# The second group norm's products, root and scale moved half an image to an image later in each engine's order, and the scaled copies in pairs

**Profile.** How to read it: one execution, slowest core, us unless ns; L and a number is a source line. 1 busy time by engine, 2 the same in 40 slices (tenths; PEclk the granted TensorE clock), 3 DMA queues, 4 the chain that set the end, 5 groups by cost and what they waited for, 6 DMA issues and landing times.

```text
span 1979.0 us, 82050 instructions
## 1 busy us (share of the span) xinstructions
PE 1626.2 (82%) x33524; PEld 1208.9 (61%) x33524; DVE 1518.3 (77%) x3567; ACT 1017.6 (51%) x2487; POOL 1316.5 (67%) x1480
## 2 busy tenths in 40 slices
PE   4778898903888888988988888889889888888886
PEld 2444454501776766766766767767667666666674
DVE  6987766604888878888888888888888887888864
ACT  3434656542555555555555555555555555555543
POOL 2263535474778777777777777777777777777753
PEclk9899999955556555556565655555655666555555
DMA  6077698963457566666665665665666665656554
GB/s 239 1 39 60 99 85 69 81 165 46 61 69 80 67 71 75 71 74 71 72 77 69 74 76 66 75 78 68 74 73 73 74 73 68 77 66 75 66 60 49
DMA packets 1650519, 148.82 MB, mean 75 GB/s; under 512 B 1630176, under 2 KB 1643744, under 8 KB 1650144
## 3 DMA queue, kind: packets, MB, share of 16 engines
q1 hardware_dynamic: 1390640, 117.87, 51.1%
q10 hardware_dynamic: 259504, 25.70, 10.8%
HBM read 40.71 MB, written 38.54 MB: 40 GB/s over the span
## 4 chain that ended last, share of the span: by engine, by line
SPq 23%; PE 17%; DVE 16%; DMA 9%; issue 8%; ACT 3%; DVEq 0%; POOL 0%; ACTq 0%; POOLq 0%
SPq L479 16%; DMA kqk<-work 8%; SPq L495 6%; PE p_kt L1641 6%; PE p_x L1685 4%; DVE work L1315 2%; DVE work L1282 2%; DVE work L1306 2%; PE p_m L1670 2%; DVE work L1375 1%; PE p_x L1676 1%; DMA late<-work 1%; DVE zs L1362 1%; DVE m L1369 1%; DVE work L1397 1%
## 5 line engine op out<-in xcount | busy, mean ns | idle before, releaser
L816 ACT ACTIVATE work<-p_kt 128x512 f16<-128x512 f32 x196 | 148.2, 756 | 215.3 <-PE p_kt L1641 215.2
L1641 PEld LDWEIGHTS p_kt<-fold,kqk 128*128 128x128 f16 x6272 | 184.9, 104 | 98.4 <-ACT work L816 47.2
L1641 PE MATMUL p_kt<-fold,kqk 128*128 128x16 f16 x6272 | 201.1, 175 | 53.0 <-DMA kqk<-work 43.6
L1614 PE MATMUL p_j<-wa,work 128*128 128x512 f16 x196 | 119.5, 610 | 148.0 <-DVE work L1282 103.0
L626 POOL TENSOR_TENSOR work<-work,rope_s 128x256 f32<-128x256 f32 x196 | 160.9, 841 | 85.5 <-DVE work L1282 85.5
L597 POOL TENSOR_TENSOR work<-work,g 128x256 f32<-128x256 f32 x98 | 71.7, 732 | 206.0 <-DVE work L1353 203.2
L1544 PE MATMUL p_j<-work 128*128 128x392 f16 x864 | 158.5, 344 | 30.7 <-POOL work L540 18.3
L1315 DVE TENSOR_TENSOR work<-work 128x256 f16<-128x256 f32 x196 | 162.0, 880 | 15.8 <-ACT work L803 15.8
L1685 PEld LDWEIGHTS p_y<-w,late 128*128 128x128 f16 x4704 | 146.6, 104 | 19.6 <-issue 9.7
L1685 PEld LDWEIGHTS p_x<-w,late 128*128 128x128 f16 x4704 | 148.9, 105 | 12.3
L1614 PEld LDWEIGHTS p_j<-wa,work 128*128 128x128 f16 x196 | 24.9, 127 | 208.3 <-issue 177.4
(11 more groups left out here) (174 smaller groups left out, 4438.5 us busy)
## 6 DMA issues: line engine op xcount, KB each, us to landing
kqk<-work SPq DMA_DIRECT2D x392, 64.0 KB, 4.7
late<-work SPq DMA_DIRECT2D x392, 64.0 KB, 3.7
late<-work SPq DMA_DIRECT2D x392, 32.0 KB, 2.5
out_y<-work ACTq DMA_DIRECT2D x49, 256.0 KB, 6.8
x_scratch<-late SPq DMA_DIRECT2D x24, 392.0 KB, 11.7
xs_scratch<-work SPq DMA_DIRECT2D x24, 392.0 KB, 6.5
work<-x_scratch ACTq DMA_DIRECT2D x49, 192.0 KB, 3.7
work<-xs_scratch SPq DMA_DIRECT2D x48, 192.0 KB, 2.9
```

Of the source, the lines that this page charges most:

```text
L816: return act.activation(kqt16[:, o, g:g + GP, :, :, :].rearrange("p g h t a -> p g a (h t)"), p_kt[:, :].rearrange("p (g a n) -> p g a n", ...
L1614: pe.matmul(p_j[k][:, 0:4 * C], tokens(s, k, 0), wa16[:, :], start=True, stop=False, skip_group_check=True)
L1641: mm = pe.matmul(p_kt[:, at:at + CS], part_of(g + k, h, a), fold16[:, :], start=True, stop=True)
```

**Old kernel.**

| what | value |
|---|---|
| time, median of 3 runs (lowest to highest) | 1983.95 us (1970.23 to 1985.82) |
| the profiled execution: its own time, its span | 1980.83 us, 1979.0 us |
| busy over the span: PE, DVE, ACT, POOL | 82%, 77%, 51%, 67% |
| stretch 200 to 250 us (convolution): PE, DVE, ACT, POOL busy | 42.37, 38.95, 28.53, 23.94 us; granted clock 0.97 |
| stretch 500 to 600 us (scan): PE, DVE, ACT, POOL busy | 86.88, 83.82, 54.10, 77.23 us; granted clock 0.56 |
| half an image on TensorE, 27 matmuls | 4.75 us as a rule, 6.29 us at 151.49 us and 6.31 us at 240.21 us |
| last matmul of the convolution's group norm starts | 397.65 us |

**Reference program.**

```python
def _gn(v, G=32, eps=1e-05):
    g = v.reshape(B_, G, C_ // G, H_, W_)
    m = jnp.mean(g, axis=(2, 3, 4), keepdims=True)
    s = jnp.var(g, axis=(2, 3, 4), keepdims=True)
    return ((g - m) / jnp.sqrt(s + eps)).reshape(v.shape)

def _L0_conv_ref(x, weight, bias, mask_weight, filter, padding):
    mask = _get_mask(x, mask_weight, filter)     # from each channel's centre of mass
    x_relu = jnp.maximum(x * mask, 0.0)
    out = lax.conv_general_dilated(x_relu, weight, ...)
    return out + bias.reshape(1, -1, 1, 1)

x = x + _L0_conv_ref(_gn(x), ...)
x = x + _L1_conv_ref(_gn(x), ...)
```

**Change tried.** For the second group norm of a finished group, TensorE's mean product goes from between the halves of image i = 1 to behind its second half, and the variance product from there to between the halves of image i = 2. VectorE's squares go from ahead of the additions of image i = 1 to its end, and the inverse and shift to between the additions of image i = 2. ScalarE's root goes to the start of turn i = 2. The scaled copies start one turn later: one in turns 3 and 4, two in each of turns 5, 6 and 7, where they were one in turns 2 to 5 and two in turns 6 and 7. GpSimd's low parts and the stores go by the same list. No operation is added or left out.

```diff
         def scaled_at(b):
 
-            q, i = (b - 2) // GB - 1, (b - 2) % GB
-            if q < 0 or i > 5:
+            q, i = (b - 3) // GB - 1, (b - 3) % GB
+            if q < 0 or i > 4:
                 return []
-            return [GB * q + k for k in ([i] if i < 4 else [4 + 2 * (i - 4), 5 + 2 * (i - 4)])]
+            return [GB * q + k for k in ([i] if i < 2 else [2 * i - 2, 2 * i - 1])]
...
 # ScalarE, turn b
                 i, q = b % GB, b // GB
+                if i == 2 and q > 0:
+                    gn_root(2 * q + 1, GB * (q - 1), GB)
                 if b + 3 < B:
...
                 if i == 4 and q < NG - 1:
                     gn_root(2 * q + 2, GB * (q + 1), GB)
-                if i == 1 and q > 0:
-                    gn_root(2 * q + 1, GB * (q - 1), GB)
                 if b + 2 < B:
                     relu(b + 2)
...
 # VectorE, image b
                 if turn:
                     gn_centre(2 * q + 2, GB * (q + 1), GB)
-                if second_turn:
-                    gn_centre(2 * q + 1, GB * (q - 1), GB)
                 add_conv(b, 0)
+                if i == 2 and q > 0:
+                    gn_scale(2 * q + 1, GB * (q - 1), GB)
                 if ahead:
                     stats_image(d)
                 add_conv(b, 1)
...
                 if second_turn:
-                    gn_scale(2 * q + 1, GB * (q - 1), GB)
+                    gn_centre(2 * q + 1, GB * (q - 1), GB)
...
 # TensorE, image b
-                if second_turn:
-                    pe.wait_ge(ev_v.sem, ev_v.count("aggr", GB * q - 1))
-                    gn_mean(2 * q + 1, GB * (q - 1), GB)
+                if i == 2 and q > 0:
+                    gn_var(2 * q + 1, GB * (q - 1), GB)
                 conv_half(b, 1)
...
                 if second_turn:
-                    gn_var(2 * q + 1, GB * (q - 1), GB)
+                    pe.wait_ge(ev_v.sem, ev_v.count("aggr", GB * q - 1))
+                    gn_mean(2 * q + 1, GB * (q - 1), GB)
```

**Effect.** About level: a run takes 0.44% less time than it did.

| what | before | after |
|---|---|---|
| time, median (lowest to highest), 20 runs of each | 1977.08 us (1970.23 to 1991.45) | 1968.01 us (1959.0 to 1978.18) |
| ratio, 95% interval | | 0.9956 (0.9938 to 0.9975) |
| span of the profiled execution | 1979.0 us | 1964.9 us |
| last matmul of the convolution's group norm starts | 397.65 us | 388.80 us |
| first projection of the scan starts | 413.07 us | 403.86 us |

The change makes the kernel faster by 0.44% by the ratio, which is 8.7 us of 1977; the two medians lie 9.1 us apart. A ratio and its interval are estimated from all the single runs, and need not be the quotient of two medians.

A forecast was written before the change was run, and what follows sets the result against it. It took TensorE to set the convolution stage's pace, with stops waiting for VectorE at the group norm. About 9 us gained less about 4 for the copies left 5 to 6: 1983.95 - 6, about 1978 us, between 1966 and 1991.

The forecast's parts named there:

- the first mechanism: Group norm products, images 9, 17, 25: TensorE does one more half (4.6 us) ahead of each, while VectorE is no earlier.
- the path to the end: From convolution stage to scan: the scan starts when the stage ends and moves up by the same 5 to 6 us.
- the price of the copies: ScalarE's third pair of scaled copies delays statistics at images 17 and 25, taking back perhaps 2 us each, about 4.
- the three gains at the norms: Second group norm, images 9, 17 and 25: about 3 us gained at each, 9 us in all.
- TensorE waits at the norm for what VectorE brings no sooner, so one half ahead shortens the wait: Mean's product, images 9, 17, 25: waits of 13.14, 5.02, 6.89 us could fall to about 8.5, 0.4, 2.3.
- About 3 us for each of the three: Norms at images 9, 17, 25: gain left after the variance's product comes later, 9 us in all.
- The six waits: TensorE's waits for mean and variance at images 9, 17, 25: 13.14 + 2.50, 5.02 + 2.61, 6.89 + 0.52 us.
- The scan behind the stage, which starts when it ends: After the convolution stage: the scan moves up by the 5 to 6 us that remain of the stage's gain.
- A third pair takes back perhaps 2 us in each: ScalarE's copies ahead of images 17 and 25: a third pair makes VectorE's statistics later, about 4 us in all.
- The variance's product comes some 1.5 us later: Images 9, 17, 25: VectorE makes the squares after both additions, about 0.5 us each, delaying the product on the clock.
- The strongest way to the other side: Third pair delays all three groups by 3.66 us; TensorE gains nothing at the stops: 1983.95 + 11, about 1995 us.

**Why the prediction was right, and where it was not.**

The prediction said 1978 us, 6 us less than the 1983.95 known then; the kernel went from 1977.08 to 1968.01 us, 9.1 us less (ratio 0.9956). Of the 10 us between 1978 and 1968.01, 6.9 lie in the starting value, a median of three runs. The direction and the first mechanism were right; the path to the end, the price of the copies, two of the three gains at the norms and one missing gain were not. These errors nearly cancel, so that the sum came near is in part luck.

**The main cause.** The load that starts the scan stands behind sixteen stores of the third group on SyncE's transfer queue, and these start earlier. The third group's images are put on the queue earlier (from 195.0 to 187.3 us behind the start of image 9, means of two executions of each kernel), because the images up to 24 pass with shorter stops. From there to the scan's first projection the time was the same, 84.1 to 84.4 us, in seven of eight profiled executions. Of these 7.7 us, 5.5 come from the two norms at images 9 and 17, 2.8 from the stretches around images 12 and 20, and 0.6 is lost between. Alone, the new order brought 3.1 us to the start of the scan and the new list of copies 4.5, each in one execution.

**TensorE waits at the norm for what VectorE brings no sooner, so one half ahead shortens the wait: right.** The mean's product at image 9 kept its place in time (151.04 and 150.96 us) and its wait fell from 13.14 to 8.54 us, as said. With the order changed alone, the scan started 3.1 us sooner and the kernel took 0.9986 of the time before (0.9972 to 1.0000). Part of the gain at the norms was lost again there: with the old list ScalarE's third copy waited 6.69 us for a store to land (4.83 us before), and the stretch from image 21 to 25 took 2.0 us longer.

**"About 3 us for each of the three": right in size for the first, not for the others.** The six waits fell from 30.7 to 21.1 us, close to the 9 us of the prediction. But from image 9 to 11 TensorE gained 3.8 us (mean of two executions), from 17 to 19 it gained 1.65, and from 25 to 27 only 0.75 (28.62 to 27.87). The prediction counted the waits and left out what stands beside them: the half behind the mean's product now waits 0.9 to 1.1 us for VectorE's addition at images 9 and 17, and that half took 6.0 to 7.4 us, where the prediction had 6.3.

**"The scan behind the stage, which starts when it ends": this step failed.** The scan does not start when TensorE ends the stage, but when the store queue has worked off sixteen transfers: eight that are issued back to back in 37 us, and eight of scaled copies, which pass through two buffers in about 40 us. With the squares put back ahead of the additions TensorE ended the stage 4.8 us sooner (383.99 against 388.80 us), the scan started 1.2 us sooner (402.62 against 403.86 us), and the time was 0.9954 of before, the same as with the change as it is. So what the norm at image 25 gains, which the prediction counted as the third of its three times 3 us, is worth next to nothing at the end.

**"A third pair takes back perhaps 2 us in each": this step failed in its sign.** The third pair did cost VectorE 3.2 us of waiting, but little of it reached TensorE: with the whole change the stretch from image 13 to 17 took 0.6 us longer and that from 21 to 25 no longer than before. The new list of copies, put alone into the kernel before, started the scan 4.5 us sooner, with the stop at image 17 at 5.50 us instead of 5.02; its time alone, 0.9980 of before (0.9954 to 1.0006), is not clear of noise. What the prediction left out is that the list also takes the copy out of ScalarE's turn 2, two turns ahead of the first group norm's own products in images 12 and 20. In each kernel whose copies start in turn 2, the two stretches around images 12 and 20 (from 11 to 13, from 19 to 21) took 22.1 to 23.2 us, in each whose copies start in turn 3, 20.8 to 20.9 us. With the copies started early again in the changed kernel, the scan came 2.5 us later and the ratio was 0.9970 (0.9952 to 0.9988). That the next images are then normalised sooner is the likely reason, but it was only argued.

**"The variance's product comes some 1.5 us later": right at two of the three.** Counted from the mean's product it came 1.6 us later at images 9 and 17, and 2.7 at image 25. There one of the squares, 0.17 us long in the kernel before, took 1.17 us beside GpSimd's mask sum, in every kernel that has the squares behind the additions. With the squares back ahead of the additions the product came 2.0 us sooner at image 25, but only 0.3 us at images 9 and 17, where the same square now met GpSimd and took 1.19 us.

**The strongest way to the other side,** that the third pair delays all three groups by 3.66 us and the kernel takes 1995 us, did not arise: no kernel with three pairs had a longer median than the kernel before.

What stays open: how much of the 4.5 us of the new list is the later start and how much the pairing. With the new order and an early start, three pairs brought the scan 2.0 us sooner than two (274.06 against 276.07 us from image 9), but two executions of the same kernel differ by about 1.5 us in this stage, and neither 0.9970 and 0.9986 for these two nor 0.9970 and 0.9961 for the early and the late start are clearly apart. A kernel without the store queue's limit was not tried: neither more buffers for the scaled copies, nor the load ahead of the third group's stores. The latter need not gain, as the loads for images 16 to 31 go out only from 433.35 us on in the kernel after, 36 us behind the first.

**What to carry to other kernels.**

Where an engine waits for a producer that comes no sooner, moving the wait behind more of its own work gains about that work, until the next user of the same producer. Before a gain on one engine is counted at the end, look for what starts the next stage: here it was a fixed 84 us of stores and the load behind them, and 4.8 us of TensorE's time beside it were worth 1.2. A merged row of transfers can hide idle time: look at single transfers, and at who waits for their landing, before a queue is called full. A list of side work is priced by which turn it leaves free as well as by which it fills.

**What the runs showed of the hardware.**

A short VectorE operation can take the time of a GpSimd operation. With the squares first, all engines at image 9:

```profile
158.68 1.50 POOL L536 TENSOR_TENSOR work<-work 128x784 f32<-128x784 f32 x1 [1.82 <-ACT work L717]
158.84 0.14 DVE L990 TENSOR_TENSOR work<-work,p_out 128x8 f32<-128x8 f32 x1
159.02 1.19 DVE L992 TENSOR_TENSOR work<-work 128x8 f32<-128x8 f32 x1
160.24 0.17 DVE L994 TENSOR_TENSOR work<-work 128x8 f32<-128x8 f32 x1
```

The same square of eight columns took 0.17 us in the kernel before. It met GpSimd the same way at image 17 in this kernel (1.19 us), and at image 25 in the kernel after:

```profile
330.87 1.17 DVE L992 TENSOR_TENSOR work<-work 128x8 f32<-128x8 f32 x1
```

At image 9 it ended when GpSimd's operation did (160.18 us), while the subtraction ahead of it, with one operand in PSUM, passed in 0.14 us. The Trainium skill, "SBUF — State Buffer", section "SBUF: two separate sides", says that VectorE and GpSimd share one pair of ports by an exclusive lock held for the whole instruction, and that a VectorE operation with two SBUF inputs needs it against a GpSimd operation that reads SBUF; the trace agrees, with 1.19 us for the one and 0.14 us for the other.

TensorE's clock fell after the stops, and not the same way twice. After the 13.14 us of idle at image 9 the granted clock of the kernel before was 0.68 from 151.5 to 156.5 us, between the two levels of 1.2 and 2.4 GHz. In the first half of image 10 it was 0.62 in the first execution and 1.00 in the second (columns: stretch, length, busy time and count of each engine, granted clock, share and GB/s of DMA):

```profile
160.60:165.10 4.50, 4.50 (x19) 2.17 (x18) 0.99 (x6) 4.29 (x9) 2.41 (x2) 0.62 1.19 58
```

```profile
159.30:163.80 4.50, 4.50 (x28) 2.57 (x29) 1.03 (x6) 4.26 (x9) 2.38 (x2) 1.00 1.21 59
```

That is 10.97 us against 9.33 for the image. A slow half costs nothing where TensorE waits behind it anyway (the half behind the mean's product at image 9 took 6.29 and 7.22 us in these two executions, and the variance's product came 9.24 us behind the mean's in both), and 1.6 us where it does not; so one execution's trace of this stage is uncertain by about that.

Stores in small packets set the pace of the queue. Kernel after, DMA from 315 to 410 us, busy tenths and GB/s in 40 slices:

```profile
DMA  5787999999999999999998884888478778888999
GB/s 57 87 90 87 103 97 87 91 87 70 103 73 101 66 107 63 111 62 106 61 87 81 87 82 42 93 79 87 45 83 87 87 86 88 87 87 95 413 413 401
DMA packets 114240, 10.27 MB, mean 108 GB/s; under 512 B 113200, under 2 KB 113328, under 8 KB 114235
```

The stores of the third group move about 87 GB/s. While the image stores run, from 325 to 365 us, the DMA engines are busy 90% or more; while the scaled copies pass through their two buffers it is mostly 70 to 90%, with dips to 40%. The last group's images, which go to a tail buffer in one transfer of 3136 KB, reach 413. The Trainium skill, "DMA: Bandwidth & Descriptors", section "Specifications", puts the smallest transfer for full rate at 512 B; the trace agrees, with 113,200 of 114,240 packets under that size.
